# Two transformer layers with experts: the gate of a chunk multiplied with the expert sum before the attention product arrives

**Trace summary.** The page is one execution under the profiler, slowest core; times in us unless marked ns, Lnnn a source line. Parts: engine busy times, 40 slices in busy tenths (PEclk is TensorE's granted clock), DMA queues, the critical chain, the costliest instruction groups (busy, mean ns, idle before and its releaser), DMA issues.

```text
span 456.0 us, 8598 instructions
## 1 busy us (share of the span) xinstructions
PE 438.2 (96%) x3046; PEld 215.5 (47%) x3046; DVE 379.1 (83%) x846; ACT 280.1 (61%) x464; POOL 265.5 (58%) x244
## 2 busy tenths in 40 slices
PE   7899986999999999999999999999999999999995
PEld 5656454554444445544454544555444354444342
DVE  1546278998998898998899997878999999887795
ACT  3665684468667545649977446547866456768750
POOL 5140541348556867528768457425879456657993
PEclk9999999999999999999999999999999999999999
DMA  6910089939763604103699612025692941113201
GB/s 259 389 38 2 23 283 173 210 71 293 152 131 70 116 1 102 47 2 96 208 243 179 120 47 48 1 70 161 216 181 55 166 112 52 47 50 80 63 0 46
DMA packets 54953, 52.54 MB, mean 115 GB/s; under 512 B 5087, under 2 KB 44543, under 8 KB 54271
## 3 DMA queue, kind: packets, MB, share of 16 engines
q1 hardware_dynamic: 54910, 52.00, 46.9%
HBM read 37.47 MB, written 13.89 MB: 113 GB/s over the span
## 4 chain that ended last, share of the span: by engine, by line
PE 81%; DVE 8%; DMA 4%; issue 2%; POOL 2%; SPq 2%; ACT 1%; DVEq 0%; ACTq 0%; POOLq 0%
PE banks L816 12%; PE banks L809 12%; PE banks L828 12%; PE banks L847 10%; PE banks L899 6%; PE banks L748 3%; PE banks L841 3%; PE banks L739 3%; PE banks L742 3%; PE banks L904 3%; PE banks L787 2%; PE banks L763 2%; DVE nmax L1373 2%; DMA oc<-in_x 2%; DMA ka<-parts_scratch 1%
## 5 line engine op out<-in xcount | busy, mean ns | idle before, releaser
L1164 POOL TENSOR_TENSOR gb<-gb,wb 128x512 f32<-128x512 f32 x64 | 84.5, 1323 | 70.4 <-ACT gb L1050 57.2
L1066 ACT ACTIVATE pk<-banks 128x1024 f32<-128x1024 f32 x96 | 94.6, 1023 | 37.4 <-PE banks L847 35.3
L1157 POOL TENSOR_SCALAR_AFFINE_SELECT pk<-pk 128x512 f32<-128x512 f32 (+1 forms) x96 | 79.2, 836 | 42.7 <-ACT pk L1066 42.2
L1373 DVE TENSOR_REDUCE nmax<-banks 128x8 f32<-128x1024 f32 x64 | 76.3, 1215 | 4.3 <-PE banks L847 4.0
L1050 ACT ACTIVATE gb<-banks,bg 128x512 f32<-128x512 f32 x64 | 44.1, 688 | 53.4 <-PE banks L809 43.0
L809 PE MATMUL banks<-xnt,wg 128*128 128x512 f32 x128 | 67.1, 612 | 0.8 <-DVE nmax L1373 0.8
L828 PE MATMUL banks<-h,wd 128*128 128x512 f32 x128 | 66.9, 612 | 0.0
L816 PE MATMUL banks<-xnt,wu 128*128 128x512 f32 x128 | 65.7, 605 | 0.1
L1168 POOL TENSOR_TENSOR orms<-oms,minus_half 128x16 f32<-128x16 f32 x16 | 48.3, 3020 | 16.4 <-DVE oms L1404 16.1
L1354 DVE SCALAR_TENSOR_TENSOR h<-banks,bu,h 128x512 f32<-128x512 f32 x64 | 47.3, 745 | 8.3 <-PE banks L816 7.4
L1340 DVE SCALAR_TENSOR_TENSOR h<-gt,gb 128x512 f32<-128x512 f32 x64 | 48.1, 757 | 0.9 <-issue 0.7
(11 more groups left out here) (263 smaller groups left out, 675.8 us busy)
## 6 DMA issues: line engine op xcount, KB each, us to landing
wb<-wt_scratch SPq DMA_DIRECT2D x64, 256.0 KB, 4.2
parts_scratch<-parts SPq DMA_DIRECT2D x16, 384.0 KB, 3.0
qa<-parts_scratch SPq DMA_DIRECT2D x32, 192.0 KB, 4.9
ka<-parts_scratch SPq DMA_DIRECT2D x32, 192.0 KB, 6.0
parts_scratch<-parts SPq DMA_DIRECT2D x16, 256.0 KB, 3.6
parts_scratch<-parts SPq DMA_DIRECT2D x16, 128.0 KB, 3.1
ha<-in_wkq SPq DMA_DIRECT2D x1, 1024.0 KB, 5.0
wb<-in_wvo SPq DMA_DIRECT2D x1, 1024.0 KB, 7.7
```

The costliest lines, as they stand in the source:

```text
L1066: A(dst.rearrange("p (h m) q -> p m h q", m=2), two_banks(step).rearrange("p m (h q) -> p m h q", q=cols), ACT.Exp, scale=SCALE1).then_inc ...
L1157: pool.affine_select(out=dst, in_=dst, compare_op=ALU.is_ge, fill=0.0, base=0, pattern=[[0, heads], [1, P]], channel_multiplier=-1).then_i ...
L1164: pw(gb[:, c % 2, :], gb[:, c % 2, :], wb[:, k % 2, j % 2, :], ALU.mult).then_inc(s_ga_done, 1)
L1373: V.tensor_reduce(dst, src, AX, ALU.max, negate=True).then_inc(s_nmax_done, 1)
```

**Starting point.**

- median of 3 runs: 457.19 us (456.81 to 460.05)
- profiled execution, own time: 457.78 us
- its span: 456.0 us
- granted TensorE clock, mean: 0.998
- PE busy: 438.2 us (96%)
- DVE busy: 379.1 us (83%)
- ACT busy: 280.1 us (61%)
- POOL busy: 265.5 us (58%)
- last down of chunk 0 (L826), on PE: 183.62 to 184.64
- both products of the end of chunk 0 (L1420, L1422), on DVE: 190.29 to 191.77

**Task.**

```python
xn = _layernorm(x)
s = _L0_attn_ref(xn, ...)
g = _silu(_L0_ffn_ref(xn, ...))
x = x + s * g
xn = _layernorm(x)
s = _L1_attn_ref(xn, ...)           # Oc @ Wo.T
# _L1_ffn_ref: 32 experts, top 8, and one shared expert
shared = dot(silu(dot(x, Wg_s) + bg_s) * (dot(x, Wu_s) + bu_s), Wd_s) + bd_s
routed = einsum('te,eth->th', w_full, down)
g = _silu(shared + routed)
x = x + s * g
```

**Change tried.** ScalarE reads the accumulated expert sum twice in a new step `sum`: once to write it out with its bias to the new tile `fa`, and then for the tanh, which was in `end` before. VectorE multiplies (tanh + 1) with `fa` in the same step, and `end` multiplies the result with the attention's product. Before, `end` held two products on VectorE, both with a PSUM operand. The first down of the next chunk waits for ScalarE's two reads instead of VectorE's second product, and `out1` of the next chunk waits for `fg` instead of the first product. In the list, `sum/0` and `sum/2` stand ahead of their `end` by some 16 steps, directly behind the last down of the chunk; `sum/1` and `sum/3` stand directly ahead of `end/1` and `end/3`; the list is else the same but that `down/33` now stands ahead of `end/1`.

```diff
-    score/1/0/1/0@0 turn/0/1/1 max/1/1/1/2@5 gate/17@4 down/16 max/1/1/2/0@5 max/1/1/2/1@2 score/1/0/1/1@0 gate/18@4
-    out1/0@6 wb/9 wb/10 silu/17 max/1/1/2/2@2 score/1/0/1/2@0 up/17@5 end/0 load/3 rest1/0 max/1/1/3/0@0
+    score/1/0/1/0@0 turn/0/1/1 max/1/1/1/2@5 gate/17@4 down/16 sum/0 max/1/1/2/0@5 max/1/1/2/1@2 score/1/0/1/1@0
+    gate/18@4 out1/0@6 wb/9 wb/10 silu/17 max/1/1/2/2@2 score/1/0/1/2@0 up/17@5 end/0 load/3 rest1/0 max/1/1/3/0@0
...
-    up/33 max/2/1/1/0@5 down/31 down/32 out1/1@2 max/2/1/1/1@3 max/2/1/1/2@0 wb/18 score/2/0/1/1@5 end/1 down/33
-    rest1/1 gate/34@6
+    up/33 max/2/1/1/0@5 down/31 down/32 out1/1@2 max/2/1/1/1@3 max/2/1/1/2@0 wb/18 score/2/0/1/1@5 down/33 sum/1
+    end/1 rest1/1 gate/34@6
...
-    norm/2/1/1 up/51@4 max/3/1/1/2@5 turn/2/1/0 score/3/0/0/0@2 wb/27 silu/52 score/3/0/0/1@0 down/50 gate/53@4
-    score/3/0/0/2@2 max/3/1/2/0@0 turn/2/1/1 up/52@6 end/2 out1/2@5 gate/54@4 rest1/2
+    norm/2/1/1 up/51@4 max/3/1/1/2@5 turn/2/1/0 score/3/0/0/0@2 wb/27 silu/52 score/3/0/0/1@0 down/50 sum/2
+    gate/53@4 score/3/0/0/2@2 max/3/1/2/0@0 turn/2/1/1 up/52@6 end/2 out1/2@5 gate/54@4 rest1/2
...
-    fin/2@1 down/66 out1/3@6 turn/3/1/1 down/67 end/3 rest1/3 fin/3@5
+    fin/2@1 down/66 out1/3@6 turn/3/1/1 down/67 sum/3 end/3 rest1/3 fin/3@5
...
# PE, out1
-                    pe.wait_ge(s_s1_read, at(c, "s1_read", 1))
+                    pe.wait_ge(s_fg_done, at(c, "fg_done", 1))
# PE, first down of a chunk
-                        pe.wait_ge(s_fg_done, at(c - 1, "fg_done", 1))
+                        pe.wait_ge(s_fth_done, at(c - 1, "fth_done", 2))
# ACT
-                elif kind == "end":
+                elif kind == "sum":
                     act.wait_ge(s_acc_ps, (c + 1) * STEPS)
                     if c:
                         act.wait_ge(s_fg_done, c)
+                    A(fa[:, :], psum[:, ACC, :], ACT.Identity, bias=bds[:, 0:1], scale=1.0).then_inc(s_fth_done, 1)
                     A(fth[:, :], psum[:, ACC, :], ACT.Tanh, bias=bdsh[:, :], scale=0.5).then_inc(s_fth_done, 1)
# DVE
+                elif kind == "sum":
+                    dve.wait_ge(s_fth_done, at(c, "fth_done", 2))
+                    V.scalar_tensor_tensor(out=fa[:, :], in0=fth[:, :], scalar=1.0, in1=fa[:, :], op0=ALU.add, op1=ALU.mult).then_inc(s_fz_done, 1)
                 elif kind == "end":
+                    dve.wait_ge(s_fz_done, at(c, "fz_done", 1))
                     dve.wait_ge(s_s1_ps, at(c, "s1_ps", 1))
-                    dve.wait_ge(s_fth_done, at(c, "fth_done", 1))
                     if c:
                         dve.wait_ge(s_fin_ps, c)
-                    V.scalar_tensor_tensor(out=fg[:, :], in0=fth[:, :], scalar=1.0, in1=one_bank(("out1", c)), op0=ALU.add, op1=ALU.mult).then_inc(s_s1_read, 1)
-                    dve.wait_ge(s_s1_read, at(c, "s1_read", 1))
-                    V.scalar_tensor_tensor(out=fg[:, :], in0=psum[:, ACC, :], scalar=bds[:, 0:1], in1=fg[:, :], op0=ALU.add, op1=ALU.mult).then_inc(s_fg_done, 1)
+                    V.tensor_tensor(fg[:, :], fa[:, :], one_bank(("out1", c)), ALU.mult).then_inc(s_fg_done, 1)
```

More of the change, by code:

```diff
@@ L142 @@
     score/2/0/0/0@4 turn/1/1/1 score/2/0/0/1@1 gate/33@0 up/32@6 down/30 score/2/0/0/2@3 score/2/0/1/0@1 silu/33
-    up/33 max/2/1/1/0@5 down/31 down/32 out1/1@2 max/2/1/1/1@3 max/2/1/1/2@0 wb/18 score/2/0/1/1@5 end/1 down/33
-    rest1/1 gate/34@6 max/2/1/2/0@0 max/2/1/2/1@4 gate/35@2 silu/34 gate/36@3 up/34@1 out0/3@4 fin/1@2 silu/35
+    up/33 max/2/1/1/0@5 down/31 down/32 out1/1@2 max/2/1/1/1@3 max/2/1/1/2@0 wb/18 score/2/0/1/1@5 down/33 sum/1
+    end/1 rest1/1 gate/34@6 max/2/1/2/0@0 max/2/1/2/1@4 gate/35@2 silu/34 gate/36@3 up/34@1 out0/3@4 fin/1@2 silu/35
     silu/36 up/35@1 back0/3 values1/2@2 gate/37@6 norm1/3 max/2/1/2/2@1 score/2/0/1/2@4 down/34 scale1/3 up/36@0
@@ L159 @@
     silu/50 up/50 max/3/1/0/1@0 max/3/1/0/2@2 gate/52@6 max/3/1/1/0@4 silu/51 max/3/1/1/1@0 down/48 wb/26 down/49
-    norm/2/1/1 up/51@4 max/3/1/1/2@5 turn/2/1/0 score/3/0/0/0@2 wb/27 silu/52 score/3/0/0/1@0 down/50 gate/53@4
[L161 to L165, removed]
+    norm/2/1/1 up/51@4 max/3/1/1/2@5 turn/2/1/0 score/3/0/0/0@2 wb/27 silu/52 score/3/0/0/1@0 down/50 sum/2
+    gate/53@4 score/3/0/0/2@2 max/3/1/2/0@0 turn/2/1/1 up/52@6 end/2 out1/2@5 gate/54@4 rest1/2 max/3/1/2/1@0
+    silu/53 score/3/0/1/0@2 score/3/0/1/1@5 values/3/0/0@4 back/3/0/0 score/3/0/1/2@5 max/3/1/2/2@2 score/3/0/2/0@0
+    down/51 up/53@5 gate/55@6 down/52 silu/54 score/3/0/2/1@0 max/3/1/3/0@2 max/3/1/3/1@5 silu/55 gate/56@4 up/54@1
+    up/55@2 gate/57@3 max/3/1/3/2@5 score/3/0/2/2@0 values/3/0/1@4 down/53 down/54 minus/3/1@2 gate/58@0 silu/56
+    back/3/0/1 wb/28 up/56@1 down/55 score/3/0/3/0@5 score/3/0/3/1@0 score/3/0/3/2@3 values/3/0/2@2 score/3/1/0/0@5
     score/3/1/0/1@0 down/56 silu/57 back/3/0/2 gate/59@3 up/57@5 silu/58 up/58@1 silu/59 score/3/1/0/2@2
@@ L330, in build @@
         fth = sb("fth", [P, CHUNK])
+        fa = sb("fa", [P, CHUNK])
         fg = sb("fg", [P, CHUNK])
@@ L435, in build @@
         s_s1_ps = sem("s1_ps")
-        s_s1_read = sem("s1_read")
+        s_fz_done = sem("fz_done")
         s_fth_done = sem("fth_done")
@@ L458, in build @@
                    oc_done=CB * GROUPS, osq=2 * CB, ms_done=2 * CB, orms_done=2 * CB,
-                   oct_sb=2 * CB, s1_ps=1, s1_read=1, fth_done=1, fg_done=1, fin_ps=1, out_done=1, out_stored=16)
+                   oct_sb=2 * CB, s1_ps=1, fth_done=2, fz_done=1, fg_done=1, fin_ps=1, out_done=1, out_stored=16)
         def at(i, name, k):
```

**Predicted.** PE was taken to bound the kernel (438.2 us busy of 456.0). Terms +1.4 + 0.5 - 0.07 gave +1.8 us at most; slack taking back about 1.1 left +0.7: 457.9 us, range 456.2 to 460.0.

**Effect.** The kernel now needs 0.86% more time.

| | before | after |
|---|---|---|
| median | 458.07 us (8 runs) | 461.88 us (460.29 to 464.05, 8 runs) |
| ratio | | 1.0086, 95% interval 1.0064 to 1.0109 |
| profiled execution, own time | 457.78 us | 461.92 us |
| its span | 456.0 us | 460.2 us |
| PE, DVE, ACT busy | 438.2, 379.1, 280.1 us | 440.4, 380.0, 282.1 us |

A forecast was written before the change was run, and what follows sets the result against it.

The forecast's parts named there:

- later slack: After the chunk ends: slack should take back about 1.1 us of the sum of +1.8 us, leaving +0.7 us.
- The last chunk's end: Behind the last matmul: both products remain, the first waiting for ScalarE's longer pair; gain 0.07 us at most, from 0.
- VectorE's delay in chunk 0: Chunk 0's new step: VectorE waits for ScalarE's pair, so the two maxima come 2.15 us later.
- waiting 0.43 us for the maxima: Chunk 0 before the change: PE already waits 0.43 us for the two maxima before out1.
- What I made of it for PE: Chunk 0: VectorE gets back 0.75 us at "end", so 1.4 us stay there.
- Chunk 2: Inner end of chunk 2: a third of chunk 0's loss, 0.5 us.
- Chunk 1: Inner end of chunk 1: the new step stands directly before "end", as in the last chunk; about 0.
- ScalarE's added passes: ScalarE: its 4 added passes of 0.69 us fall in its idle time.
- The strong case: Three inner ends: each holds VectorE and PE 2.15 us, nothing regained, 463.6 us; slower by over 1% got chance 0.08.

**Why the prediction missed: right mechanism, a loss that I let later slack repay, and a chunk costed at a third.**

The change made the kernel 0.86% slower (461.88 us against 458.07), some 3.9 us. The prediction was 457.9 us, 0.7 above the 457.19 known then, with a range up to 460.0, 2.8 above.

**The main cause.** The new early product holds VectorE, which works through its list in order, ahead of maxima and a transpose on which PE waits. In chunk 0 VectorE stood idle for 2.07 us until the tanh was there, PE then waited 1.56 us for the maximum that frees a bank, and PE fell back by 1.89 us. In chunk 2 the product stood in front of the maximum and the transpose ahead of the attention product, and PE fell back by 1.52 us there, 1.57 with what follows. With only VectorE's product moved back to the end step, the kernel took 457.64 us, ratio 0.9982 (0.9959 to 1.0006), though ScalarE made its additional passes as early as in the changed kernel.

**The last chunk's end: right.** I held that no product would be saved there, because ScalarE's pair of passes (1.27 us) ends just when the attention's second half does, and that the gain would be 0.07 us at most. The stretch from the first pass to the last product went from 2.78 to 2.72 us, and PE got back 0.07 us.

**VectorE's delay in chunk 0: about right.** I took 2.15 us; the maxima began 2.55 us later, of which 0.60 had come before the change acts, so 1.95 us. The 0.75 us that VectorE should win at the end step came too: its distance fell from 2.55 to 1.76 us.

I also read PE as waiting 0.43 us for the maxima before the change. That row was of the weight load; PE itself went into the attention product at 186.77 without a wait. No term of the sum hung on it.

**What I made of it for PE: wrong, the first step that failed.** I subtracted those 0.75 us, which left 1.4 us, and then let later slack take 1.1 us of the sum of 1.8, for which I had no row. PE kept all of its 1.89 us. VectorE's gain at the end step came after PE had already stood still, at a place where PE wasn't waiting for VectorE, and from there to the next chunk's end PE's distance didn't change by 0.02 us. PE is 96% busy and sets the pace; the time in which it stood still was not made up in any later stretch. Moving only the early product of chunk 0 behind the two maxima took away the whole step of chunk 0 and gave 460.03 us, ratio 1.0039 (1.0007 to 1.0072). What cost was the wait for the tanh and the product ahead of the maxima, and not that VectorE multiplies early.

**Chunk 2: the term was mis-sized, the second step that failed.** I put it at a third of chunk 0, 0.5 us, with no row of its place. It was 1.52 us, and 1.57 with what follows. There was no wait for the tanh. VectorE spent 1.12 us on the product and 0.54 us more on the next product `on` (0.95 instead of 0.41), and of these 1.66 us PE felt 1.52. The early product took 1.12 us there and 0.69 in the other chunks because GpSimd was selecting in SBUF beside it and had started 0.16 us earlier: with the expert sum read from PSUM, with its bias, and the + 1 of the gate left out, it took 0.74 us beside the same work, and PE's step fell from 1.52 to 1.07 us (one execution). The Trainium skill, page "SBUF — State Buffer", section "Who interferes with whom", says that a VectorE instruction with two SBUF inputs contends with a GpSimd instruction that reads SBUF, and one with at most one SBUF input, outside the 2-port perf modes, doesn't. The trace agrees: 1.12 against 0.74 us, and before the change 0.69 and 0.75 us, as elsewhere, for the two products with an operand in PSUM, with GpSimd at work ahead of both. Which of the two engines is longer went by the start. GpSimd's product had run beside `on` before the change too, but both started together; `on` took 0.41 us and GpSimd's product 1.54 instead of 1.26. With the early product started 0.04 us ahead of a select, it took 0.68 us and the select 1.14 instead of 0.64. The change had turned two products with a PSUM operand into one with and one without. I had costed the one without at 0.69 us from its size alone.

**Chunk 1: about right.** I said about 0; PE fell back by 0.15 us, and by 0.16 to 0.17 in each of the three kernels whose product had another place in chunk 0 or in both 0 and 2.

**ScalarE's added passes: right.** I held that the four passes of 0.69 us fall in its idle time. With both parts at the end step the ratio was 1.0013 (0.9983 to 1.0044), with ScalarE's part early and VectorE's at the end 0.9982 (0.9959 to 1.0006).

**The sum.** With nothing repaid, 1.89 + 0.15 + 1.57 - 0.07 = 3.54 us, within the interval of the measured ratio (2.9 to 5.0 us). My terms before the repayment were 1.8, so the repayment of 1.1 and the shortfall of 1.1 in chunk 2 weigh the same, and the 0.5 in chunk 0 comes on top. The strong case that I gave, 463.6 us, was nearer to what happened than the likely one, in part by luck: it took three chunks at 2.15 us each, and they were 1.89, 0.15 and 1.57.

**What to carry to other kernels.**

An operation that is moved ahead in an engine that works in order is paid by everything behind it that the bottleneck waits for; ask at that place when its input comes, and put it behind the work that PE needs, which here gave back the whole step of one chunk. Where PE is busy throughout, count each time it stands still in full and take nothing off for work saved later on an engine that PE isn't waiting for there. A product moved from a PSUM operand to two SBUF operands has to be costed with what GpSimd is doing at its start.

**What I had not expected of the hardware.**

Half a microsecond can come from the operands and from which engine starts first: the same shape of 128x512 on VectorE took 0.69 us alone with both operands in SBUF, and 0.69 to 0.75 with one of them in PSUM, GpSimd beside it or not. With both operands in SBUF it took 1.12 and 1.35 us where a select of GpSimd had started 0.16 and 0.29 us earlier, and 0.68 us where the select started 0.04 and 0.05 us later. In these last two it was the select that became longer, by 0.50 and 0.48 us (0.64 to 1.14, 1.09 to 1.57).

The granted clock was at half (1.2 GHz) for 3.4 us of the changed kernel's profiled execution, from 75.5 us on, and at full speed before and behind. PE had waited 2.06 us for a DMA just before:

```profile
75.17 0.40 PE L842 MATMUL banks<-mask_h,ident_h 64*128 64x256 bf16 x4 [2.06 <-DMA ka<-parts_scratch]
...
76.75 2.07 PE L810 MATMUL banks<-xnt,wg 128*128 128x512 f32 x2
```

The same pair took 1.12 us in the kernel before, behind a longer wait of 2.44 us and with no fall of the clock. PE was 0.55 us ahead of the kernel before when the stretch began and 0.60 us behind at 80.6 us; this is the first step of the staircase. It lies over 100 us ahead of the change. The profile of the kernel with only VectorE's product moved back had a stretch of 6.8 us at the same place although that kernel isn't slower. The one with both parts at the end had none, behind a wait of 2.08 us. I take it for the chance of one execution; why it falls in some and not in others was not tried.

What it is worth can be read from the 25 executions of the kernel before that were taken with the experiments. The ten with a mean granted clock of 0.997 or more took 456.5 to 457.4 us, and the fifteen below that 457.6 to 461.7. The change isn't confused with it: the two executions of the changed kernel with a mean clock of 0.998 and 0.999 took 460.3 and 461.4 us.
